# Attention scores of a decoder layer: bf16 six-term stacks against float32 row tiles

## The chip, the cores and the metric

One core of a Trainium2 chip runs the whole kernel in one launch. The metric is device time in microseconds (us) of one execution; lower is better. The engines are TensorE (PE; its weight loads are listed as PEld), VectorE (DVE), ScalarE (ACT), GpSimd (POOL) and SyncE (SP), which issues most DMAs.

## What is computed

A post-norm decoder layer on x (8 x 512 x 256, float32): self-attention with 16 heads of 16, cross-attention to a context of the same size with an added score bias, and a feed-forward layer of 8 experts of which each token takes 2.

```
Q, K, V = x @ wq + bq, x @ wk + bk, x @ wv + bv        # each reshaped to (B*16, 512, 16)
scores  = einsum('bqd,bkd->bqk', Q, K) / sqrt(16)
attn    = softmax(scores); ctx = einsum('bqk,bkd->bqd', attn, V)
out     = layernorm(ctx @ wo + bo + x) * gamma + beta
x       = layernorm(x + out)
x       = layernorm(x + cross_attention(x, context, bias))
x       = layernorm(x + mixture_of_experts(x))
```

The reshape is a plain one: a head is 32 consecutive tokens of 256 numbers read as 512 rows of 16. So 128 tokens hold four whole heads, and the first attention needs nothing from outside its 128 tokens.

## The kernel before

The 4096 tokens are 32 units of 128. The first phase is a software pipeline over units: iteration i works on unit i+3 in stage `front` (projections, q and k brought to their layout), i+2 in `peak` (scores with queries on partitions, whose row maximum is taken, and the keys and values of the cross-attention), i+1 in `row` (the 16 x 128 maxima turned into rows and moved by DMA beside the queries), i in `soft` (scores with keys on partitions, minus the maximum, and their exponential into `prob`), i-1 in `attn`, i-2 in `cross`, i-3 in `route`. Seven iterations (-3 to 3) are written out, 24 run in a loop of four per turn, and seven (28 to 34) are written out again. The second phase runs the experts over 71 tiles of sorted tokens, and a third normalises.

Each engine runs its own list of 16 slots k per iteration, in the order of the program, with semaphores between engines. In slot k TensorE issues one score matmul for `peak` into bank k % 2 of `pm` (L759) and one for `soft` into bank k % 2 of `pe` (L767), then perhaps value sums (L778, at k = 10 and k = 2), then `side(k)`. VectorE takes the maximum of one bank (L1154), then its side work. ScalarE runs `side(k)` first and then the exponential of one bank (L935). With two banks each, TensorE writes one while the other is read.

TensorE's side work by slot: k = 0 L632 (q and k projection), 1 L637 (v), 2 L643, 3 L664, 4 L670, 5 L652 (transposes of the value sums, after ScalarE's copy L846) and L678, 6 L685 (cross scores), 7 L659 (transposed maxima) and L692, 8 L703, 9 L708 (output projection, after ScalarE's copy L908), 10 L725 (transposes of the cross probabilities, after ScalarE's exponential L915), 11 L729 and L730, 14 L737 and 15 L742. ScalarE's side work: k = 4 L846, 8 L908, 10 L915, 11 L923 among others.

For float32 accuracy from bf16 matmuls, q and k are split into high, middle and low bf16 parts by ScalarE (L859, L860, L868, L869) and VectorE (L1044, L1087 to L1093) and laid out as six products of 16 rows, a stack of 96 rows. TensorE turns the stacks in four groups of eight transposes (L718, at k = 8, 11, 12, 13), and ScalarE copies each out of PSUM (L837, 1024 elements). Three more rows carry the three parts of the negated maximum (99 rows in L767). All four heads of a unit lie beside each other on the same partitions.

Of the kernel before, what the change touches and what calls it, by code (L numbers as in the profile page):

```python
# [14 lines left out]
P = 128  # L15
E = 256
# [11 lines left out]
TERMS = 6  # L28
KROWS = TERMS * D
VW = D + 1  # L30
OW = 32
NE = 8
# [61 lines left out]
def build_decoder(nc, a, out):  # L94

    ctx = ExitStack()
    with ctx:
# [45 lines left out]
        prob = carve(NJ * HEADS * S)  # L143
        vs = carve(4 * HEADS * NJ * VW).rearrange("p (u h w) -> p u h w", u=4, h=HEADS)
        carve(HEADS * NJ * S // 2 - 4 * HEADS * NJ * VW)
        qs = [carve(HEADS * S // 2).bitcast(BF16) for _ in range(4)]
# [3 lines left out]
        q32 = carve(3 * E, arena1)  # L150
        xq = carve(G * TERMS * D // 2, arena1).bitcast(BF16).rearrange("p (g a d) -> p g a d", g=G, a=TERMS)
        xk = carve(G * TERMS * D // 2, arena1).bitcast(BF16).rearrange("p (g a d) -> p g a d", g=G, a=TERMS)
# [3 lines left out]
        carve(4 * ET * FF - carved["b_arena1"], arena1)  # L156
        ks = [carve(HEADS * S // 2, arena1).bitcast(BF16) for _ in range(4)]
# [91 lines left out]
        mrow_t = pv[:, 1, 0:P // 2].bitcast(BF16)  # L249
# [14 lines left out]
        s_h = sem("high_parts")  # L264
        s_r = sem("first_rest")
        s_m = sem("middle_parts")
        s_rep = sem("parts_replicated")
        s_tr = sem("stack_transposed")
        s_stk = sem("stack_written")
# [3 lines left out]
        s_xm = sem("max_parts")  # L273
# [89 lines left out]
        NCONST = 16  # L363

        STACKS = [8, 11, 12, 13]
        SUMS = {10: (0, 1), 2: (2, 3)}
# [42 lines left out]
        def _(sp):  # L409
# [16 lines left out]
            def iteration(st_, _):  # L426
# [12 lines left out]
                if u.real():  # L439
                    sp.wait_ge(s_mrow, at(u.n + 1))  # L440
                    for t in range(3):
                        sp.dma_start(qs[u.r][KROWS + t:KROWS + t + 1, :].rearrange("o (m q) -> o m q", q=P),
                                     mrow[16 * t:16 * t + 16, :]).then_inc(s_mr[u.r], 16)
                u = st_["front"]
                if u.real():
                    sp.wait_ge(s_q32, at(2 * u.n + 2))
                    sp.nop(nofuse=True)
                    if not (u.among_first(4)):
                        sp.wait_ge(s_pv, at(4 * u.n - 12))
# [13 lines left out]
            def with_weights(st_, entry):  # L463
# [3 lines left out]
                if not soft.fixed():  # L467
                    return
                if soft.off == UNITS - 3:
                    sp.wait_ge(s_vt, UNITS)  # L470
                    sp.wait_ge(s_tr, 4 * UNITS)
                    for g in range(4):
                        sp.wait_ge(s_vs[g], 256 * UNITS // 4)
                    load_w1(0, 1, 2, 3)
                if soft.off == UNITS - 2:
                    sp.wait_ge(s_mxq, 16 * UNITS)
                    sp.wait_ge(s_qkt, 16 * (UNITS - 2))
                    load_w1(4)
                    load_w2(6)
                if soft.off == UNITS - 1:  # L480
                    sp.wait_ge(s_pv, 4 * UNITS - 3)
                    load_w2(0)
                    sp.wait_ge(s_pv, 4 * UNITS - 2)
                    load_w2(1)
                    sp.wait_ge(s_qkt, 16 * UNITS)
                    load_w1(5)
                    load_w2(7)
                if soft.off == UNITS:
                    sp.wait_ge(s_pv, 4 * UNITS - 1)
                    load_w2(2)  # L490
                    sp.wait_ge(s_pv, 4 * UNITS)
                    load_w2(3, 4)

            load_w1(6, 7)
            load_w2(5)
# [36 lines left out]
        def _(pool):  # L532
            for t, v in ((identf, 0.0), (identb, 0.0), (before, 1.0), (onesb, 1.0), (half, -0.5)):
                pool.memset(t[:], v).then_inc(s_k, 1)
            pool.memset(xv[:, :, D:VW], 1.0).then_inc(s_k, 1)
            pool.memset(pad[:], 0.0).then_inc(s_k, 1)
# [77 lines left out]
        def _(pe):  # L614
# [10 lines left out]
            def side(k, st_):  # L625
# [28 lines left out]
                if k == 7 and row.real():  # L654
                    if attn.real():
                        pe.wait_ge(s_c, at(attn.n + 1))
                    pe.wait_ge(s_xm, at(4 * row.n + 4))
                    pe.nop(nofuse=True)
                    nc.tensor.transpose(mrow_t[0:48, :], xm[:].rearrange("p a b -> p (a b)"), identb[:]).then_inc(s_mt, 1)  # L659
# [50 lines left out]
                if k in STACKS and front.real():  # L710
                    n, z = STACKS.index(k), k % 2
                    if n % 2 == 0:
                        pe.wait_ge(s_rep, at(2 * front.n + 1 + n // 2))
                    bank(z, s_stk, 4 * front.n + n + 1)
                    for t in range(8):
                        g = 8 * (n % 2) + t
                        group = 4 * (g % 4) + g // 4
                        last = nc.tensor.transpose(zb(z)[0:KROWS, t * P:t * P + P], (xq if n < 2 else xk)[:, group].rearrange("p a d -> p (a d)"),  # L718
                                                   identb[:])
                    last.then_inc(s_tr, 1)  # L720
# [23 lines left out]

            def iteration(st_, entry):
# [5 lines left out]
                for k in range(16):  # L751
                    hh, j = divmod(k, NJ)
                    q0 = hh * S
                    if peak.real():
                        if k == 0:
                            pe.wait_ge(s_stk, at(4 * peak.n + 4))
# [4 lines left out]
                    if soft.real():  # L761
                        if k == 0:
                            pe.wait_ge(s_mr[soft.r], at(48 * soft.b + 48))
# [549 lines left out]
```

## Time and profile before

| | |
|---|---|
| median of 3 runs | 1506.27 us (1505.92 to 1508.42) |
| profiled execution | 1507.75 us, its span 1506.0 us |
| TensorE busy | 1374.2 us (91%) |
| VectorE busy | 921.2 us (61%) |
| ScalarE busy | 767.7 us (51%) |
| mean granted TensorE clock | 0.963 of full |

All rows come from the profiled execution. Times of the timeline are from the start of its span. A matmul in float32 shows as two records, a float32 transpose or a bf16 matmul as one. Records of TensorE overlap each other at their ends, so the sum of their durations is more than the time they take.

### The profile page before, as it was taken

The numbers are of one execution on the slowest core, as the hardware profiler recorded it, in microseconds if no ns is written. First come the engines' busy times: TensorE is split into PE (matmuls) and PEld (weight loads), VectorE is DVE, ScalarE is ACT, GpSimd is POOL, SyncE is SP. The second block draws the span as 40 slices with busy tenths as digits, with TensorE's granted clock in tenths as the row PEclk, the third lists the DMA queues.
The fourth block names the chain that finished last, engine by engine and source line by source line (L and its number), as shares of the span: only waits on it lengthen the run. The fifth ranks groups of instructions, "written<-read, shape, count | busy, mean of one in ns | idle before, by whom it ended". The sixth has DMA issues, their size and how long they took to land.

```text
span 1506.0 us, 33301 instructions
## 1 busy us (share of the span) xinstructions
PE 1374.2 (91%) x8766; PEld 969.9 (64%) x8767; DVE 921.2 (61%) x2889; ACT 767.7 (51%) x1867; POOL 335.0 (22%) x333
## 2 busy tenths in 40 slices
PE   4899999998999999998999885799999999999990
PEld 2445555555554554555555443799999999999980
DVE  5777887887787887887888744333333333333325
ACT  2477676675675775766767661233333333333322
POOL 1001212112112121121121222333222322222222
PEclk8999999999999999999999997899999999999995
DMA  6111212112112111121121264222222222222216
GB/s 192 32 43 29 63 34 58 39 35 59 36 36 58 36 46 51 33 60 36 35 62 27 66 265 162 65 42 36 38 35 35 37 37 37 37 35 35 38 22 226
DMA packets 81970, 88.40 MB, mean 59 GB/s; under 512 B 35360, under 2 KB 70432, under 8 KB 79712
## 3 DMA queue, kind: packets, MB, share of 16 engines
q1 hardware_dynamic: 68112, 68.46, 15.4%
q0 software_dynamic: 13776, 19.09, 7.5%
q14 instruction: 61, 0.50, 0.1%
q8 instruction: 21, 0.34, 0.1%
HBM read 55.17 MB, written 27.47 MB: 55 GB/s over the span
## 4 chain that ended last, share of the span: by engine, by line
PE 75%; ACT 9%; DVE 6%; issue 6%; DMA 1%; SPq 1%; ACTq 0%; POOL 0%; DVEq 0%; POOLq 0%
PE p_pv L820 16%; PE p_pm L807 9%; PE p_pe L807 8%; PE p_pv L778 8%; PE p_pm L759 4%; PE p_pe L767 4%; PE p_pz L685 4%; PE p_pz L737 3%; PE p_pz L632 3%; ACT b_arena L935 3%; ACT b_arena L837 3%; PE p_pz L637 2%; PE p_pz L678 2%; PE p_pz L708 2%; DVE b_nmx L1154 2%
## 5 line engine op out<-in xcount | busy, mean ns | idle before, releaser
L1154 DVE TENSOR_REDUCE b_nmx<-p_pm 128x1 f32<-128x512 f32 x512 | 345.7, 686 | 58.2 <-PE p_pm L759 57.8
L935 ACT ACTIVATE b_arena<-p_pe 128x512 f32<-128x512 f32 x512 | 309.6, 608 | 85.4 <-PE p_pe L767 84.6
L820 PE MATMUL p_pv<-b_arena,b_kx 128*128 x1136 | 256.8, 379 | 0.0
L820 PEld LDWEIGHTS p_pv<-b_arena,b_kx 128*128 128x128 f32 x1136 | 210.8, 191 | 25.4
L603 POOL DMA_INDIRECT sums<-b_vx,b_kept x71 | 142.5, 2007 | 356.9 <-DVE b_vx L1226 321.3
L1226 DVE SCALAR_TENSOR_TENSOR b_vx<-p_pv,b_kept,b_bw 128x256 f32<-128x256 f32 x71 | 34.3, 484 | 305.8 <-PE p_pv L820 222.8
L759 PE MATMUL p_pm<-b_arena 96*128 96x512 bf16 x512 | 198.3, 387 | 14.1 <-DVE b_nmx L1154 10.1
L767 PE MATMUL p_pe<-b_arena 99*128 99x512 bf16 x512 | 196.4, 385 | 7.8 <-ACT b_arena L935 5.3
L554 POOL TENSOR_TENSOR b_rs<-b_ve,b_half 128x1 f32<-128x1 f32 x96 | 59.4, 619 | 582.5 <-DVE b_ve L988 581.8
L952 ACT ACTIVATE b_kx<-p_pm,b_b 128x128 f32<-128x128 f32 x288 | 82.0, 368 | 173.6 <-PE p_pm L807 173.6
L952 ACT ACTIVATE b_kx<-p_pe,b_b 128x128 f32<-128x128 f32 x280 | 79.8, 368 | 169.9 <-PE p_pe L807 169.9
L807 PE MATMUL p_pm<-b_x1t,b_arenaf 128*128 128x128 f32 x1152 | 135.8, 277 | 0.0
L837 ACT ACTIVATE b_arena<-p_pz 96x1024 bf16<-96x1024 bf16 x128 | 131.7, 1032 | 7.8 <-PE p_pz L718 7.8
L807 PEld LDWEIGHTS p_pm<-b_x1t,b_arenaf 128*128 128x128 f32 x1152 | 132.9, 194 | 0.1
L807 PE MATMUL p_pe<-b_x2t,b_arenaf 128*128 128x128 f32 x1120 | 130.8, 275 | 0.0
L778 PE MATMUL p_pv<-b_arena 128*17 128x512 f32 x1024 | 127.7, 618 | 0.7 <-ACT b_arena L935 0.7
L807 PEld LDWEIGHTS p_pe<-b_x2t,b_arenaf 128*128 128x128 f32 x1120 | 127.8, 192 | 0.0
L1208 DVE COPY b_arenaf<-b_arena 128x2048 f32 x71 | 87.4, 1231 | 40.8 <-issue 36.5
L767 PEld LDWEIGHTS p_pe<-b_arena 99*128 99x128 bf16 x512 | 50.8, 99 | 64.9 <-ACT b_arena L935 39.0
L718 PEld LDWEIGHTS p_pz<-b_identb,b_arena 128*96 128x96 bf16 x1024 | 72.0, 127 | 30.0 <-ACT b_arena L837 9.4
L718 PE MATMUL p_pz<-b_identb,b_arena 128*96 128x128 bf16 x1024 | 81.8, 225 | 5.2 <-DVE b_arena L1089 4.8
L577 POOL DMA_INDIRECT sorted_x<-b_pl,b_slot x64 | 65.2, 1018 | 90.3 <-DVE b_pl L1134 80.6
(166 smaller groups left out, 1858.4 us busy)
## 6 DMA issues: line engine op xcount, KB each, us to landing
b_arena<-in_w SPq DMA_DIRECT2D x16, 1024.0 KB, 9.3
b_xg<-sorted_x SPq DMA_DIRECT2D x71, 129.0 KB, 2.1
b_arena<-b_arena SPq DMA_DIRECT2D x512, 8.5 KB
b_phi<-in_phi SPq DMA_DIRECT2D x32, 256.0 KB, 3.3
b_arena<-in_xt SPq DMA_DIRECT2D x32, 128.0 KB, 2.4
b_arena<-in_ct SPq DMA_DIRECT2D x32, 128.0 KB, 2.6
b_xin<-in_x SPq DMA_DIRECT2D x32, 128.0 KB, 2.7
sums<-b_pl SPq DMA_DIRECT2D x32, 128.0 KB, 1.7
```

What stands on the lines that cost most here:

```text
L603: pool.indirect_dma_start(sums, bass.IndirectOffsetOnAxis(ap=kept[:, t.r, 1:2].bitcast(U32), axis=0), yo[:, t.r % 2, :], None, bounds_chec ...
L718: last = nc.tensor.transpose(zb(z)[0:KROWS, t * P:t * P + P], (xq if n < 2 else xk)[:, group].rearrange("p a d -> p (a d)"), identb[:])
L759: nc.tensor.matmul(pm[:, k % 2, :], qs[peak.r][0:KROWS, q0 + j * P:q0 + j * P + P], ks[peak.r][0:KROWS, q0:q0 + S], start=True, stop=True) ...
L767: nc.tensor.matmul(pe_[:, k % 2, :], ks[soft.r][0:KROWS + 3, h4 * S + j4 * P:h4 * S + j4 * P + P], qs[soft.r][0:KROWS + 3, h4 * S:h4 * S + ...
L778: last = nc.tensor.matmul(osum[OW * h:OW * h + VW, :], vs[:, u.r, h, jj * VW:jj * VW + VW], prob[:, (jj * HEADS + h) * S:(jj * HEADS + h + ...
L807: last = nc.tensor.matmul(hbank[:, c // 4, (c % 4) * P:(c % 4) * P + P], w1f[:, t.r % 2, e * FF + c * P:e * FF + c * P + P], xT[:, e, :], ...
L820: last = nc.tensor.matmul(pv[:, o.r % 2, 0:E], hidden[o.r % 2][:, c * P:c * P + P], arena2[:, bass.ds(expert * (FC * E) + c * E, E)], star ...
L837: act.activation(o, zb(z)[0:KROWS, :].rearrange("p (g h s) -> p g h s", g=8, h=HEADS), ACT.Copy).then_inc(s_stk, 1)
L935: act.activation(prob[:, c0:c0 + S], pe_[:, k % 2, :], ACT.Exp, scale=0.25).then_inc(s_exp, 1)
L952: last = act.activation(hidden[t.r % 2][:, c * P:c * P + P], (pm, pe_)[t.r % 2][:, c // 4, (c % 4) * P:(c % 4) * P + P], ACT.Gelu, bias=b1 ...
L1154: dve.tensor_reduce(nmx[:, peak.r % 2, k:k + 1], pm[:, k % 2, :], AX.X, ALU.max, negate=True).then_inc(s_red, 1)
L1208: dve.tensor_copy(w1f[:, n.r % 2, :], w1[:, bass.ds(expert * (ET * FF), ET * FF)]).then_inc(s_fw, 1)
```

## The change

Queries and keys stay float32. VectorE adds the bias into a layout of 32 columns per group (16 or 17 used) and turns q and k with two block transposes (32 x 32 blocks), which puts head h of a unit on partitions 32h to 32h+15. The maximum is one float32 row on partition 32h+16, against a row of ones. So each head's scores are a matmul of 16 or 17 rows on a row tile of its own.

There are 8 steps, one at each even k. A step issues four float32 matmuls on the four row tiles: two heads for `peak` into both banks of `pm`, the two other heads for `soft` into both banks of `pe`. VectorE then takes the maximum of both banks in one instruction and ScalarE the exponential of both in one. ScalarE does it ahead of `side(k)`. The value sums move from (0, 1) at k = 10 to 0 at k = 10 and 1 at k = 12. The stacks, their copies and the split maxima are gone; four row DMAs replace three; the expert weights are loaded into other free places, six of 16 MB in the first written-out iterations and 10 MB late.

TensorE:

```diff
-        SUMS = {10: (0, 1), 2: (2, 3)}
+        SUMS = {10: (0,), 12: (1,), 2: (2, 3)}
...
+            def scores(step, peak, soft):
+                j, pair = divmod(step, 2)
+                if peak.real():
+                    if step == 0:
+                        pe.wait_ge(s_qkt_t, at(peak.n + 1))
+                    if not (peak.first() and step == 0):
+                        pe.wait_ge(s_red, at(8 * peak.n + step))
+                if soft.real():
+                    if step == 0:
+                        pe.wait_ge(s_mr[soft.r], at(64 * soft.b + 64))
+                    if not (soft.first() and step == 0):
+                        pe.wait_ge(s_exp, at(8 * soft.n + step))
+                for i in range(2):
+                    if peak.real():
+                        r0 = RT * (2 * pair + i)
+                        nc.tensor.matmul(pm[:, i, :], qt[peak.r][r0:r0 + D, j * P:j * P + P], kt[peak.r][r0:r0 + D, :],
+                                         start=True, stop=True).then_inc(s_mxq, 1)
+                    if soft.real():
+                        r0 = RT * (2 - 2 * pair + i)
+                        nc.tensor.matmul(pe_[:, i, :], kt[soft.r][r0:r0 + D + 1, j * P:j * P + P], qt[soft.r][r0:r0 + D + 1, :],
+                                         start=True, stop=True).then_inc(s_qkt, 1)
...
                 for k in range(16):
...
+                    if k % 2 == 0:
+                        scores(k // 2, peak, soft)
```

ScalarE:

```diff
                 for k in range(16):
+                    if k % 2 == 0 and soft.real():
+                        j, pair = divmod(k // 2, 2)
+                        c0 = (j * HEADS + 2 - 2 * pair) * S
+                        if pair == 0 and not soft.first():
+                            act.wait_ge(s_pv, at(16 * soft.n - 12 + 4 * j))
+                        act.wait_ge(s_qkt, at(16 * soft.n + k + 2))
+                        act.activation(prob[:, c0:c0 + 2 * S], pe_[:, :, :].rearrange("p a s -> p (a s)"), ACT.Exp, scale=0.25).then_inc(s_exp, 1)
                     side(k, st_)
-                    if soft.real():
-                        j, h = divmod(k, HEADS)
-                        c0 = (j * HEADS + h) * S
-                        if h == 0 and not soft.first():
-                            act.wait_ge(s_pv, at(4 * soft.n - 3 + j))
-                        act.wait_ge(s_qkt, at(16 * soft.n + k + 1))
-                        act.activation(prob[:, c0:c0 + S], pe_[:, k % 2, :], ACT.Exp, scale=0.25).then_inc(s_exp, 1)
```

VectorE:

```diff
-            for g in range(4):
-                dve.memset(ks[g][KROWS:KROWS + 3, :], 1.0).then_inc(s_k, 1)
...
                 if k == 1 and front.real():
                     dve.wait_ge(s_pqk, at(front.n + 1))
-                    dve.tensor_tensor(q32[:, 0:2 * E], pz[:, 0, :], bqkv[:, 0:2 * E], ALU.add).then_inc(s_q32, 1)
+                    for t in range(2):
+                        o = qk[:, G * t:G * t + G, 0:D].rearrange("p (j g) d -> p g j d", j=NJ)
+                        x, y = (v.rearrange("p (g j d) -> p g j d", j=NJ, d=D) for v in (pz[:, 0, t * E:t * E + E], bqkv[:, t * E:t * E + E]))
+                        last = dve.tensor_tensor(o, x, y, ALU.add)
+                    last.then_inc(s_q32, 1)
...
+                if k == 3 and front.real():
+                    dve.wait_ge(s_q32, at(2 * front.n + 1))
+                    if not front.among_first(4):
+                        dve.wait_ge(s_qkt, at(16 * front.n - 48))
+                    for t, dst in ((0, qt), (1, kt)):
+                        last = dve.transpose(dst[front.r], qk[:, G * t:G * t + G, :].rearrange("p a w -> p (a w)"))
+                    last.then_inc(s_qkt_t, 1)
...
-                    if peak.real():
-                        dve.wait_ge(s_mxq, at(16 * peak.n + k + 1))
-                        dve.tensor_reduce(nmx[:, peak.r % 2, k:k + 1], pm[:, k % 2, :], AX.X, ALU.max, negate=True).then_inc(s_red, 1)
+                    if k % 2 == 0 and peak.real():
+                        j, pair = divmod(k // 2, 2)
+                        dve.wait_ge(s_mxq, at(16 * peak.n + k + 2))
+                        c0 = 2 * NJ * pair + j
+                        dve.tensor_reduce(nmx[:, peak.r % 2, c0:c0 + NJ + 1:NJ], pm[:, :, :], AX.X, ALU.max, negate=True).then_inc(s_red, 1)
```

## Rows read from the trace of the kernel before

**Rows 1.** The page, part 1: busy us, share of the span, instructions.

```profile
PE 1374.2 (91%) x8766; PEld 969.9 (64%) x8767; DVE 921.2 (61%) x2889; ACT 767.7 (51%) x1867; POOL 335.0 (22%) x333
```

**Rows 2.** Windows: stretch, length, busy us of each engine, TensorE clock, DMA.

```profile
600.00:626.10 26.10, 25.45 (x167) 14.80 (x163) 21.39 (x69) 18.47 (x40) 5.29 (x7) 1.00 0.16 41
```

**Rows 3.** Timeline of TensorE in a steady iteration: start us, length us.

```profile
603.50 0.65 PE L652 MATMUL p_pv<-b_identf,b_ot 128*128 128x128 f32 x4 [0.27 <-ACT b_ot L846]
603.99 1.06 PE L678 MATMUL p_pz<-b_arena,b_arenaf 128*128 128x128 f32 x8
605.33 1.88 PE L685 MATMUL p_pz<-b_kx,b_qxt 128*128 x4
607.04 0.38 PE L759 MATMUL p_pm<-b_arena 96*128 96x512 bf16 x1
607.26 0.38 PE L767 MATMUL p_pe<-b_arena 99*128 99x512 bf16 x1
607.57 0.24 PE L659 MATMUL p_pv<-b_identb,b_xm 128*48 128x128 bf16 x1
...
609.00 0.63 PE L718 MATMUL p_pz<-b_identb,b_arena 128*96 128x128 bf16 x8
...
609.90 1.03 PE L708 MATMUL p_pz<-b_arenaf,b_cxt 128*128 128x256 f32 x4
...
610.99 0.38 PE L767 MATMUL p_pe<-b_arena 99*128 99x512 bf16 x1
611.30 1.91 PE L778 MATMUL p_pv<-b_arena 128*17 128x512 f32 x16
613.14 0.66 PE L725 MATMUL p_pz<-b_identf,b_arenaf 128*128 128x128 f32 x4
...
629.67 0.65 PE L652 MATMUL p_pv<-b_identf,b_ot 128*128 128x128 f32 x4 [0.17 <-ACT b_ot L846]
```

**Rows 4.** Timeline of ScalarE in the same iteration.

```profile
602.67 0.61 ACT L846 ACTIVATE b_ot<-p_pv 128x512 f32<-128x512 f32 x1
...
608.58 0.75 ACT L908 ACTIVATE b_cxt<-p_pz 64x256 f32<-64x256 f32 x2
...
611.33 0.72 ACT L915 ACTIVATE b_arenaf<-b_arenaf,b_nmx 128x512 f32<-128x512 f32 x1
611.94 0.20 ACT L915 ACTIVATION_READ_ACCUMULATOR b_arenaf<-b_arenaf,b_nmx 128x1 f32 x1
```

**Rows 5.** Groups by line and form: busy us, mean ns, idle before them.

```profile
L1154 DVE TENSOR_REDUCE b_nmx<-p_pm 128x1 f32<-128x512 f32 x512 | 345.7, 686 | 58.2 <-PE p_pm L759 57.8
L837 ACT ACTIVATE b_arena<-p_pz 96x1024 bf16<-96x1024 bf16 x128 | 131.7, 1032 | 7.8 <-PE p_pz L718 7.8
L1030 DVE TENSOR_TENSOR b_arena<-p_pz,b_arena 128x256 f32<-128x256 f32 x32 | 13.3, 416 | 2.5 <-DMA b_arena<-b_arena 2.2 <-PE p_pz L637 0.3
```

**Rows 6.** Line L778: duration in ns, shortest, median and longest.

```profile
L778 PE MATMUL p_pv<-b_arena x1024: 592/593/1062, 72.9 to 900.0; 128*17 128x512 f32 x171
```

**Rows 7.** Timeline of the start, SyncE, VectorE and TensorE.

```profile
1.25 0.42 SPq L420 DMA_DIRECT2D b_arena<-in_bqkv  x1
...
7.71 1.76 DVE L971 MEMSET b_arena<- 3x2048 bf16 x1 [0.38 <-issue]
...
11.11 3.75 PE L632 MATMUL p_pz<-b_arena 128*128 128x512 f32 x4 [11.11 <-POOL b_before L547]
...
25.54 0.61 PE L759 MATMUL p_pm<-b_arena 96*128 96x512 bf16 x1 [1.17 <-ACT b_arena L837]
```

**Rows 8.** DMA issues: size, us from issue to landing.

```profile
b_arena<-in_bqkv SPq DMA_DIRECT2D x1, 384.0 KB, 6.2
```

**Rows 9.** Timeline of TensorE where iterations 4, 28, 30 and 32 begin.

```profile
153.35 0.38 PE L759 MATMUL p_pm<-b_arena 96*128 96x512 bf16 x1
...
808.37 0.38 PE L759 MATMUL p_pm<-b_arena 96*128 96x512 bf16 x1
...
860.39 0.60 PE L767 MATMUL p_pe<-b_arena 99*128 99x512 bf16 x2
...
898.70 0.62 PE L778 MATMUL p_pv<-b_arena 128*17 128x512 f32 x4 [0.69 <-ACT b_arena L935]
```

More of the change, by code:

```diff
@@ L143, in build_decoder @@
         prob = carve(NJ * HEADS * S)
+        qt, kt = zip(*[(carve(S), carve(S)) for _ in range(4)])
         vs = carve(4 * HEADS * NJ * VW).rearrange("p (u h w) -> p u h w", u=4, h=HEADS)
[L145 to L146 removed]
         w2 = arena2[:, :].rearrange("p (e c n) -> p e c n", e=NE, c=FC)
@@ L468, in with_weights @@
                     return
+                if 0 <= soft.off < 4:
+                    load_w1(3 + soft.off)
+                if soft.off == 3:
+                    load_w1(7)
+                    load_w2(7)
                 if soft.off == UNITS - 3:
                     sp.wait_ge(s_vt, UNITS)
-                    sp.wait_ge(s_tr, 4 * UNITS)
+                    sp.wait_ge(s_qkt_t, UNITS)
                     for g in range(4):
                         sp.wait_ge(s_vs[g], 256 * UNITS // 4)
-                    load_w1(0, 1, 2, 3)
+                    load_w1(0, 1, 2)
                 if soft.off == UNITS - 2:
-                    sp.wait_ge(s_mxq, 16 * UNITS)
                     sp.wait_ge(s_qkt, 16 * (UNITS - 2))
-                    load_w1(4)
-                    load_w2(6)
[L480 to L495, printed above, removed]
+                    load_w2(4)
+                if soft.off == UNITS - 1:
+                    sp.wait_ge(s_qkt, 16 * UNITS)
+                    load_w2(5)
+                    for e in range(2):
+                        sp.wait_ge(s_pv, 16 * UNITS - 12 + 4 * e)
+                        load_w2(e)
+                if soft.off == UNITS:
+                    for e in range(2, NJ):
+                        sp.wait_ge(s_pv, 16 * UNITS - 12 + 4 * e)
+                        load_w2(e)
+                    load_w2(6)
             sp.dma_start(b1[:].rearrange("p (e c) -> p e c", e=NE), a["b1"]).then_inc(s_b, 16)
@@ L709, in side @@
                     last.then_inc(s_o, 1)
[L710 to L720, printed above, removed]
                 if k == 10 and cross.real():
@@ L849, in side @@
                     if not row.first():
-                        act.wait_ge(s_mr[row.plus(-1).r], at(48 * row.plus(-1).b + 48))
-                    act.activation(mrow[0:48, :], mrow_t[0:48, :], ACT.Copy).then_inc(s_mrow, 1)
+                        act.wait_ge(s_mr[row.plus(-1).r], at(64 * row.plus(-1).b + 64))
+                    act.activation(mrow[0:16, :], mrow_t[0:16, :], ACT.Copy).then_inc(s_mrow, 1)
                 if k == 3 and route.real():
@@ L854, in side @@
                     act.activation(pl[:, route.r % 2, 1, 0:E], pl[:, route.r % 2, 0, 0:E], ACT.Copy).then_inc(s_pl2, 1)
-                if k == 3 and front.real():
-                    act.wait_ge(s_q32, at(2 * front.n + 1))
-                    if not front.first():
-                        act.wait_ge(s_tr, at(4 * front.n))
-                    act.activation(xq[:, :, 0, :], q32[:, 0:E].rearrange("p (g d) -> p g d", g=G), ACT.Copy)
-                    act.activation(xk[:, :, 0, :], q32[:, E:2 * E].rearrange("p (g d) -> p g d", g=G), ACT.Copy).then_inc(s_h, 1)
                 if k == 2 and cross.real():
@@ L1039, in prompt @@
                     dve.tensor_scalar(pl[:, g, 0, 0:E], y2[:], mv[:, 2, 0:1], rs[:, 2:3], ALU.subtract, ALU.mult).then_inc(s_x2, 1)
-                if k == 5 and front.real():
-                    dve.wait_ge(s_h, at(front.n + 1))
-                    for t, h in ((0, xq[:, :, 0, :]), (1, xk[:, :, 0, :])):
-                        q = groups(q32[:, t * E:t * E + E])
-                        last = dve.tensor_tensor(q, q, h, ALU.subtract)
-                    last.then_inc(s_r, 1)
                 if k == 6 and attn.real():
```

105 lines of the change are left out of this document (20 added, 85 removed).

## Prediction

> **What bounds the kernel now.** I read the busy lines first, then a steady iteration by windows, by groups and on the timelines of TensorE and ScalarE, last the start and the iteration boundaries. TensorE is busy 91% of the span [rows 1]; in a window as long as a steady iteration it is busy 25.45 of 26.10 us at full clock (1.00), VectorE 21.39, ScalarE 18.47 [rows 2]. Its order is written by hand and it waits in it: an iteration is TensorE's queue plus its waits. L652 comes again after 26.17 us [rows 3]. A record there overlaps the next by 0.16 us (two score records of 0.38 stand 0.22 apart), so I take 0.16 off the end of each TensorE row and call the rest its held time: 32 score records hold 7.0 us, the four groups of L718 transposes 4 x 0.47 = 1.9 [rows 3]. Waits are small now: L652 has 0.27 us behind ScalarE's copy L846. L708 has none behind L908, and L725 none behind L915, since ScalarE makes these copies ahead of the exponential of the same slot [rows 3, 4].
>
> **What is removed.** The bf16 score matmuls (7.0 us of TensorE) and the L718 transposes (1.9); on ScalarE four L837 copies of 1.03 [rows 5] and four small ones; on VectorE the splitting of q and k and of the maxima. ScalarE and VectorE have idle time already [rows 2], so only TensorE's 8.9 us count.
>
> **What is added on TensorE.** Eight steps (0 to 7, at k = 0, 2, ... 14), each of four float32 matmuls on four row tiles. Nothing here runs on row tiles. The nearest row is L778: float32, 512 columns, four column tiles, 16 records in 1.91 us [rows 3], each 0.59 [rows 6]: four waves of four records, 0.44 apart. Eight matmuls give these 16 records, so a step's four give two waves: the step holds TensorE 0.86 us, and its last result is there after 0.44 + 0.59 = 1.03. Bounds: this, and one after another (8 x 0.44 = 3.5 us); I take the first, the same type and length. A change of tiling costs about 0.09 on the way in (L659 and L778 start 0.31 after L767, not 0.22) and 0.10 on the way out (L778 holds 1.75, L725 starts 1.84 after it) [rows 3]. There are 15 more per iteration: 1.4 us.
>
> **The lost double buffer.** A step fills both banks of pm and pe; the next waits for the whole maximum and the whole exponential. L837 reads 1024 elements in 1.03 us, so the exponential of 1024 is 1.03. From 256 to 512 elements VectorE goes from 0.416 (L1030) to 0.686 (L1154), so 1024 cost 0.686 + 0.54 = 1.22 (bounds: L837's 1.03 and twice L1154, 1.37) [rows 5]. With 0.04 and 0.06 us for the signals, steps are at least 1.03 + 0.04 + 1.22 + 0.06 = 2.35 us apart, 2.16 without a maximum.
>
> **The moved exponential.** ScalarE now runs the exponential of slot k before its side work of slot k. So each copy of an even k stands behind an exponential whose scores TensorE was only just given, and TensorE waits for the copy. From the step's start: the exponential ends at 2.10, the next activation starts at 2.0. At k = 4, L846 (0.61) ends at 2.6, and L652, due at 1.85, starts at 2.72. At k = 8, L908 (0.75) ends at 2.75, and L708, due at 1.32, starts at 2.8. At k = 10, L915 (0.72, readout 0.20) ends at 2.9, and L725, due at 2.0, starts at 2.95 [rows 4]. That is 0.87 + 1.48 + 0.95 = 3.3 us; behind these waits stand L678, the next steps and all that follows in TensorE's queue.
>
> **The sum of an iteration**, step to step in us, from [rows 3] less 0.16 (L632 has L685's form, L637 and L742 have L708's, L737 is twice L708's):
> 0: 0.96 + 1.72 + 0.87 + 0.09 = 3.65.
> 1: 0.95 + L778 1.72 + 0.10 + four small transposes 0.49 + 0.09 = 3.35.
> 2: 2.72 + L652 0.49 + L678 0.90 + 0.09 = 4.20.
> 3: 0.96 + L685 1.72 + L659 0.31 + four transposes 0.46 + 0.09 = 3.54.
> 4: 2.80 + L708 0.87 + 0.09 = 3.76.
> 5: 2.95 + L725 0.50 + small 0.15 = 3.60.
> 6: half of L778, 1.9, so the distance: 2.35.
> 7: 0.96 + 1.74 + 0.87 + 0.09 = 3.66.
> Together 28.11 against 26.1: +2.01. VectorE keeps up. Its two block transposes of 128x512 are in no row; bounds 0.42 (L1030) and 1.37 each; I take 0.69, L1154's length; they lie behind step 2, which lasts 4.2. Were that cover gone, they would cost 1.4. SP issues a fourth row transfer ahead of its 16 value moves; both are due only in the next iteration: nothing.
>
> **Start.** Four memsets of the ks rows (1.76 us each, the last from 7.71) hold back GpSimd's masks and so TensorE until 11.11; they go. Then the bias load decides, issued at 1.25 [rows 7] and landed 6.2 later [rows 8]; with the loads behind it I take 8.0. The first score matmul stands at 25.54 [rows 7]. Now: L632 and L637 4.8 us at half clock, v added and q, k turned 1.7: 14.5, so -11.0. With maxima only, an iteration pays the distances: 3.65 + 7 x 2.35 = 20.1 (21 for the first), so 21 + 20.1 + 20.1, then 23.8, 27.9 and 28.1 as stages join: 141.0. From 25.54 to 153.35 [rows 7, 9] there are 127.8: +13.2. Start: +2.2.
>
> **The rest.** 24 iterations lie between 153.35 and 808.37 [rows 9]; their pauses at the turns of the loop stay: 24 x 2.01 = +48.2. Two more to 860.39: 28.1 + 26.8 against 52.0, +2.9. Two without maxima before 898.70, 38.3 us [rows 9], become 2.16 + 3.35 + 3.3 + 3.54 + 3.76 + 3.6 + 2.16 + 2.8 = 24.7 and 24.2: +10.6. Then only the order of weight loads changes (10 MB late instead of 13): 0. Sum: 2.2 + 48.2 + 2.9 + 10.6 = +63.9. The profiled execution took 1507.75 us (span 1506.0), the runs' median is 0.1% below, 1506.27: 1570.
>
> **Rivals.** (1) *The row tiles' weight loads queue.* A float32 load of 128 columns with its matmul goes every 0.11 us (L678: eight in 1.06) [rows 3], and L778 loads only 17 columns. If four loads queue, the last matmul starts 0.33 us later, in TensorE's queue and in both chains: 0.33 x 8 x 30 iterations = +79, 1649. For it: no row shows wide loads side by side. Against: the four use different partitions. Its far end, no overlap at all, is +2.6 us a step, +620.
> The Trainium skill, "TensorE: Matmul & The Clock Gate", section "Part 3: Packing small matmuls — row/col tiling", gives four row tiles of 32 rows and 512 columns a measured speed-up of 3.07, not 4. An estimate by it: 3.44 / 3.07 = 1.12 us a step, +62, 1632. No row here shows row tiles.
> (2) *The copies don't wait, queue time decides* (the other side). Steps 2, 4, 5 would be 3.33, 2.35 and 2.54, the iteration 24.8: -1.3 x 24 = -31, the start -6, the last four iterations 0: 1470. It decides once an iteration's waits fall below 1.3 us. For it: ScalarE loses over 4 us of work. Against: an exponential can't start before 1.07, whatever its load.
> (3) *Tiling changes are free on row tiles and a third of the copies' wait is covered*: 4 steps x 0.19 + 1.0 = 1.8 us less, x 30 = -54: 1516.
>
> **Chances and range.** Forecast (own range 1544 to 1598) 0.52; (1) 0.20; (3) 0.14, a little of it no change; (2) 0.14. No change means within 0.2%, about what a measurement of this kernel can tell. Faster 0.14, same 0.03, slower 0.83. The range 1512 to 1655 leaves out (2) and the far end of (1).
>
> **What would show it.** In the changed profile: score records in waves of four, 0.44 apart (else rival 1); the maximum at 1.22, the exponential at 1.03; L652, L708 and L725 after waits on ScalarE of 3.3 us together; steady iterations of 28.1; the first score matmul at 14.5; iterations without maxima of 24.5. It would be wrong if the waves lay further apart, if 17 float32 rows took one wave, or if the clock fell below 1.00 in the longer waits.

## The result and the profile after

The change made the kernel slower: 1740.21 us (median of 4 runs, 1725.75 to 1751.36) against 1506.86 us for the kernel before on the same chip, 1.154 times (95% interval 1.145 to 1.163). Forecast were 1570 us and a range of 1512 to 1655: the sign was right, the time is 170 us off and outside the range. The profiled execution has a span of 1749.4 us. L734 and L738 are now the score matmuls (before L759 and L767), L759 the value sums, L1097 the maximum, L894 the exponential, L1033 the block transposes, and L616, L636, L669, L692, L698 are what L632, L652, L685, L708 and L725 were.

The page, part 1 and the clock line of part 2 (mean granted clock in 40 equal slices, in tenths):

```profile
PE 1551.3 (89%) x8766; PEld 947.0 (54%) x8767; DVE 868.1 (50%) x2341; ACT 612.4 (35%) x1355; POOL 334.9 (19%) x336
...
PEclk7576889987789799879988889688999999999995
```

ScalarE and VectorE lost work, as meant; TensorE gained 177 us of busy time against [rows 1], on the same number of instructions. The clock line gives the greater part of the reason: more than half of the slices ahead of the experts' stage stand at 5 to 8 tenths.

Windows of one iteration each, and of the two iterations that have maxima but no exponentials yet:

```profile
518.80:548.40 29.60, 26.09 (x168) 12.55 (x164) 20.80 (x57) 13.69 (x24) 5.32 (x8) 1.00 0.10 28
548.40:584.50 36.10, 33.92 (x168) 15.38 (x164) 21.50 (x58) 13.70 (x24) 5.80 (x8) 0.76 0.16 46
...
16.90:50.80 33.90, 23.74 (x53) 8.83 (x53) 12.35 (x16) 1.91 (x3) 0.93 (x2) 0.60 0.12 31
50.80:81.40 30.60, 24.14 (x59) 8.94 (x57) 12.62 (x14) 0.89 (x3) 0.00 (x0) 0.56 0.10 27
```

Against 26.10 us in [rows 2] an iteration takes 29.6 us where the granted clock is 1.00 throughout, and 30 to 40 us where it is not; only 5 of the loop's 24 ran at full clock from end to end. The same matmuls take 33.92 us of TensorE in the one window and 26.09 in the other.

TensorE in the iteration at full clock (start us, length us, in brackets the wait before it; the waves hold four records each, of which one stands):

```profile
518.79 1.98 PE L616 MATMUL p_pz<-b_arena 128*128 128x512 f32 x4
520.61 1.03 PE L621 MATMUL p_pz<-b_arena 128*128 128x256 f32 x4
521.57 0.69 PE L734 MATMUL p_pm<-b_arena 16*128 16x512 f32 x1
...
522.10 0.59 PE L734 MATMUL p_pm<-b_arena 16*128 16x512 f32 x1
...
522.64 1.91 PE L759 MATMUL p_pv<-b_arena 128*17 128x512 f32 x16
...
528.00 0.65 PE L636 MATMUL p_pv<-b_identf,b_ot 128*128 128x128 f32 x4 [0.70 <-ACT b_ot L818]
...
536.01 1.13 PE L692 MATMUL p_pz<-b_arenaf,b_cxt 128*128 128x256 f32 x4 [1.33 <-ACT b_cxt L868]
...
540.21 0.65 PE L698 MATMUL p_pz<-b_identf,b_arenaf 128*128 128x128 f32 x4 [1.01 <-ACT b_arenaf L875]
...
543.42 0.69 PE L734 MATMUL p_pm<-b_arena 16*128 16x512 f32 x1 [0.48 <-DVE b_nmx L1097]
```

ScalarE beside it:

```profile
534.28 1.02 ACT L894 ACTIVATE b_arena<-p_pe 128x1024 f32<-128x1024 f32 x1 [1.35 <-PE p_pe L738]
535.21 0.75 ACT L868 ACTIVATE b_cxt<-p_pz 64x256 f32<-64x256 f32 x2
```

The four score matmuls of a step do run together, in two waves. The copy L868 stands behind an exponential that itself waited 1.35 us for this step's scores, and L692 waits for the copy: what [rows 4] showed with the copies ahead of the exponential is turned round. The new forms, by groups:

```profile
L1097 DVE TENSOR_REDUCE b_nmx<-p_pm 128x2 f32<-128x1024 f32 x256 | 313.8, 1226 | 255.0 <-PE p_pm L734 254.8
L1033 DVE STREAM_TRANSPOSE b_arena<-b_arena 128x512 f32<-128x512 f32 x64 | 41.4, 685 | 0.0
...
L894 ACT ACTIVATE b_arena<-p_pe 128x1024 f32<-128x1024 f32 x256 | 262.2, 1024 | 554.3 <-PE p_pe L738 554.3
```

And the start:

```profile
8.30 3.75 PE L616 MATMUL p_pz<-b_arena 128*128 128x512 f32 x4 [8.30 <-DMA b_arena<-in_ct]
...
15.24 1.13 PE L734 MATMUL p_pm<-b_arena 16*128 16x512 f32 x4 [1.73 <-DVE b_arena L1033]
...
27.03 2.08 PE L734 MATMUL p_pm<-b_arena 16*128 16x512 f32 x4 [4.74 <-DVE b_nmx L1097]
...
34.47 2.07 PE L734 MATMUL p_pm<-b_arena 16*128 16x512 f32 x4 [1.35 <-DVE b_nmx L1097]
37.90 2.08 PE L734 MATMUL p_pm<-b_arena 16*128 16x512 f32 x4 [1.35 <-DVE b_nmx L1097]
```

VectorE beside it, and the granted clock (column with 1.00 and 0.50) ahead of 26.7 us and behind it:

```profile
25.41 0.42 DVE L992 TENSOR_TENSOR b_arena<-p_pz,b_arena 128x256 f32<-128x256 f32 x1 [4.26 <-DMA b_arena<-b_arena]
25.76 1.22 DVE L1097 TENSOR_REDUCE b_nmx<-p_pm 128x2 f32<-128x1024 f32 x1
```

```profile
20.00:26.70 6.70, 2.29 (x9) 0.87 (x7) 2.04 (x4) 0.00 (x0) 0.00 (x0) 1.00 0.18 50
26.80:50.80 24.00, 18.36 (x41) 6.50 (x41) 9.45 (x12) 1.91 (x3) 0.00 (x0) 0.50 0.07 17
```

The first scores stand 10.3 us earlier than in [rows 7]. Then the gain goes. The second maximum (step 1) stands behind the addition of the value bias of the next unit (L992), which waits 4.26 us for the DMAs that move the values of the first. With one pair of banks TensorE waits with it, 4.74 us, and in this wait the clock falls to half. At half clock a step is 2.08 us of matmuls and 1.35 us of waiting for the maximum, one behind the other, 3.43 us. Measured at the first matmul of an iteration (L616, before L632), iteration 4 begins at 213.5 us (before 153.8), iteration 28 at 1021.2 (808.8), and the experts' first L787 at 1194.0 (before, L807, 951.0). So of 243 us of span, 60 arise before iteration 4, 153 in 24 iterations, 31 behind them, and none in the experts.

### The profile page after: what moved, and what is told of

It is laid out like the page before. It is cut to its first block, busy times and chain, and to the rows that moved or that the text cites. A ratio compares the mean times of both kernels' runs of the same rounds, so it can differ in the third digit from the quotient of the medians.

```text
span 1749.4 us, 31096 instructions
## 1 busy us (share of the span) xinstructions
PE 1551.3 (89%) x8766; PEld 947.0 (54%) x8767; DVE 868.1 (50%) x2341; ACT 612.4 (35%) x1355; POOL 334.9 (19%) x336
## 4 chain that ended last, share of the span: by engine, by line
PE 80%; issue 7%; DVE 5%; ACT 5%; DMA 1%; SPq 1%; POOL 0%; ACTq 0%; DVEq 0%; POOLq 0%
PE p_pm L734 19%; PE p_pv L800 14%; PE p_pm L787 7%; PE p_pe L787 7%; PE p_pv L759 6%; PE p_pz L710 5%; PE p_pz L669 4%; PE p_pz L616 3%; PE p_pz L692 2%; DVE b_nmx L1097 2%; PE p_pe L738 2%; PE p_pz L698 2%; PE p_pz L715 2%; PE p_pz L662 2%; ACT b_cxt L868 1%
## 5 line engine op out<-in xcount | busy, mean ns | idle before, releaser
L894 ACT ACTIVATE b_arena<-p_pe 128x1024 f32<-128x1024 f32 x256 | 262.2, 1024 | 554.3 <-PE p_pe L738 554.3
L1097 DVE TENSOR_REDUCE b_nmx<-p_pm 128x2 f32<-128x1024 f32 x256 | 313.8, 1226 | 255.0 <-PE p_pm L734 254.8
L734 PE MATMUL p_pm<-b_arena 16*128 16x512 f32 x1024 | 355.4, 772 | 32.9 <-DVE b_nmx L1097 31.2
L738 PE MATMUL p_pe<-b_arena 17*128 17x512 f32 x1024 | 346.9, 755 | 2.6 <-ACT b_arena L894 2.6
L759 PE MATMUL p_pv<-b_arena 128*17 128x512 f32 x1024 | 170.8, 770 | 0.0
L734 PEld LDWEIGHTS p_pm<-b_arena 16*128 16x128 f32 x1024 | 92.0, 215 | 145.5 <-DVE b_nmx L1097 52.0
L787 PE MATMUL p_pm<-b_x1t,b_arenaf 128*128 128x128 f32 x1152 | 136.2, 277 | 0.0
L787 PEld LDWEIGHTS p_pm<-b_x1t,b_arenaf 128*128 128x128 f32 x1152 | 133.4, 194 | 0.1
L787 PE MATMUL p_pe<-b_x2t,b_arenaf 128*128 128x128 f32 x1120 | 130.8, 275 | 0.0
L787 PEld LDWEIGHTS p_pe<-b_x2t,b_arenaf 128*128 128x128 f32 x1120 | 127.8, 192 | 0.0
L738 PEld LDWEIGHTS p_pe<-b_arena 17*128 17x128 f32 x1024 | 90.2, 211 | 10.3 <-ACT b_arena L894 6.9
L710 PE MATMUL p_pz<-b_vx,b_arenaf 128*128 (+1 forms) x256 | 90.0, 512 | 1.5 <-ACT b_arenaf L883 1.5
L759 PEld LDWEIGHTS p_pv<-b_arena 128*17 128x17 f32 x1024 | 21.8, 103 | 125.2 <-issue 125.2
```

The source lines that it names most:

```text
L710: last = nc.tensor.matmul(pz[:, 0, 0:E], p5t[:, j, :], vx[:, bass.ds(par * (QB * E) + j * E, E)], start=j == 0, stop=j == QB - 1)
L734: nc.tensor.matmul(pm[:, i, :], qt[peak.r][r0:r0 + D, j * P:j * P + P], kt[peak.r][r0:r0 + D, :], start=True, stop=True).then_inc(s_mxq, 1)
L738: nc.tensor.matmul(pe_[:, i, :], kt[soft.r][r0:r0 + D + 1, j * P:j * P + P], qt[soft.r][r0:r0 + D + 1, :], start=True, stop=True).then_inc ...
L759: nc.tensor.matmul(osum[OW * h:OW * h + VW, :], vs[:, u.r, h, jj * VW:jj * VW + VW], prob[:, (jj * HEADS + h) * S:(jj * HEADS + h + 1) * S ...
L787: last = nc.tensor.matmul(hbank[:, c // 4, (c % 4) * P:(c % 4) * P + P], w1f[:, t.r % 2, e * FF + c * P:e * FF + c * P + P], xT[:, e, :], ...
L894: act.activation(prob[:, c0:c0 + 2 * S], pe_[:, :, :].rearrange("p a s -> p (a s)"), ACT.Exp, scale=0.25).then_inc(s_exp, 1)
```

## Experiments

Below, *time at half clock* is 2 x (1 - mean granted clock) x span, since 1.2 GHz is half of the 2.4 GHz that a granted clock of 1.00 stands for. It is 111 us for the kernel before (0.963 over 1506.0) and 455 us after (0.870 over 1749.4). It is taken from the profiled run; the other runs of the changed kernel come to 386 to 432 us. Expectations below name 71 us for the kernel before, which leaves out the experts' stage, and 75 us for before_single_buffers; by the measure used here the two have 111 and 163 us. Two theories: **W**, TensorE's waits bring the clock down; **R**, score matmuls that use 16 and 17 of a tile's 32 rows do.

**copies_first** undoes the moved exponential alone.

```
                 for k in range(16):
+                    side(k, st_)
                     if k % 2 == 0 and soft.real():
                         ...
                         act.activation(prob[...], pe_[...], ACT.Exp, scale=0.25).then_inc(s_exp, 1)
-                    side(k, st_)
```

> The changed kernel with ScalarE's side work of a slot ahead of its exponential again, as in the kernel before. The changed kernel has 29.56 us in a steady iteration at full clock and takes 1740; in many of its iterations TensorE's clock is at half for 7 to 17 us. Both theories: the waits before L636, L692 and L698 (0.8, 1.3 and about 0.9 us) go, a steady iteration at full clock comes to about 26.8. Theory W (TensorE's waits bring the clock down): with the waits gone the clock returns to at least 0.95 over the span, and the time to about 1500 to 1540. Theory R (score matmuls of 16 and 17 rows bring it down, whatever the waits): the clock stays near 0.87 and the time falls only to about 1640 to 1680.

1602.56 us (ratio 1.061, 1.057 to 1.065), 138 us less than the changed kernel. Its iteration at full clock is 27.70 us, time at half clock 222 us. The time lies between what W and what R expected. So the copies' waits cost 1.9 us an iteration and much of the clock: in the 24 iterations of the loop the time at half clock is 24 us, not 232; of the rest 85 us lie ahead of iteration 4 and 41 in the experts' stage. The waits of an iteration did not all go: one of 1.17 us for the exponential, and two of 0.29 and 0.47 us for the maximum, took their place.

**rows_32** undoes nothing in the schedule: the score matmuls take all 32 rows of their tile, of which the rows added hold zeros.

```
-  qt[peak.r][r0:r0 + D, j * P:j * P + P], kt[peak.r][r0:r0 + D, :]
+  qt[peak.r][r0:r0 + RT, j * P:j * P + P], kt[peak.r][r0:r0 + RT, :]
-  kt[soft.r][r0:r0 + D + 1, j * P:j * P + P], qt[soft.r][r0:r0 + D + 1, :]
+  kt[soft.r][r0:r0 + RT, j * P:j * P + P], qt[soft.r][r0:r0 + RT, :]
```

> The changed kernel with all 32 rows of each row tile given to the score matmuls; the added rows are zeros, so the result is the same. Nothing else changes. Theory R: more rows in use raise the granted clock, from 0.87 to 0.93 or more, and the time falls by 60 us or more. Theory W: the waits are the same, so clock (0.86 to 0.89) and time (1725 to 1751) stay. Both: the waves stay 0.53 us apart, a full-clock iteration stays at 29.6.

1654.64 us (1.098, 1.095 to 1.101): 86 us less. An iteration at full clock, its waits included, takes as long as in the changed kernel:

```profile
280.00:309.50 29.50, 26.06 (x168) 12.52 (x164) 20.74 (x56) 13.68 (x24) 5.32 (x8) 1.00 0.15 45
```

but the time at half clock is 158 us, not 455 (all runs: 158 to 185 against 386 to 455). In the loop the waits alone do not bring the clock down; it takes the few rows. The added rows hold zeros, so it is the rows that the matmul names that count here; they do so though they hold nothing. W as the whole cause fell here.

**before_single_buffers** and **before_exp_first** put one disadvantage each into the kernel before: TensorE waits for the newest maximum and exponential (`k - 1` becomes `k` in both waits), or ScalarE runs the exponential ahead of its side work.

> The kernel before with TensorE waiting for the newest maximum and the newest exponential in every slot, so that the two banks of each no longer overlap; its matmuls are the same (bf16, 96 and 99 rows, whole array). TensorE then waits in most slots with short side work. Theory W: the clock falls below 0.93, as in the changed kernel. Theory R: the clock stays at 0.95 or more though TensorE waits more, and the time rises only by the waits, to about 1620.

> The kernel before with only ScalarE's order changed: the exponential of a slot ahead of the slot's side work. It gives the moved exponential by itself. The copies L846, L908 and L915 then stand behind a 0.6 us exponential whose scores take 0.4 us: expected about 0.5 to 0.7 us of TensorE wait at each of L652, L708 and L725, an iteration of about 27.6 for 26.1, 1550 us. Theory W expects the clock a little under 0.96 too; theory R leaves it at 0.96.

One run each. Single buffers: 1670.20 us, an iteration of 30.3 us at full clock, waits of 114.5 us for L1154 and 51.4 us for L935 in the whole run, and 163 us at half clock. That is more waiting than in the changed kernel, on matmuls of 96 and 99 rows, and in the loop the clock holds: 20 us at half clock there, as in the kernel before. It does not hold in the start. The two iterations with maxima alone, in this kernel (first two lines) and in the kernel before:

```profile
25.90:51.30 25.40, 19.02 (x68) 10.40 (x67) 14.06 (x27) 6.15 (x10) 0.00 (x0) 0.61 0.11 28
51.30:75.10 23.80, 17.30 (x72) 9.74 (x72) 15.17 (x33) 6.42 (x11) 0.00 (x0) 0.67 0.04 7
...
25.90:42.40 16.50, 13.23 (x69) 7.29 (x69) 13.09 (x29) 5.93 (x10) 0.00 (x0) 0.91 0.11 27
42.40:59.00 16.60, 13.46 (x71) 7.84 (x70) 14.11 (x32) 6.20 (x11) 0.00 (x0) 0.90 0.09 22
```

So in this stage the waits bring the clock down by themselves, on wide matmuls too. The run is 50 us longer than the 1620 that R allowed for the waits. Exponential first: 1546.23 us, an iteration of 27.5 us, 102 us at half clock.

**copies_first_rows_32** joins the first two.

> The changed kernel with both edits together: ScalarE's side work ahead of the exponential, and score matmuls on all 32 rows of their tile (the rows added hold zeros; q and k keep their values). If the half clock needs score matmuls on 16 and 17 rows (theory R), it goes back to what rows_32 showed, under 100 us, with the steady iteration at the 27.7 us of copies_first: 24 loop iterations and the others at +1.6 us or a little more, about 1565 to 1575 us. If what is left of the half clock in copies_first comes from TensorE's remaining waits (theory W), the time stays near 1600 us.

1572.48 us (1.042, 1.039 to 1.045), 27.70 us an iteration, 148 us at half clock. The time is R's; the time at half clock went to rows_32's, as R said.

**before_narrow** and **before_single_narrow** ask for R in the old form of matmul, bf16 and not tiled: `0:KROWS` and `0:KROWS + 3` become `0:D` in the four score operands.

> The kernel before with every score matmul on the first 16 rows of its stacks (the high parts alone; the correcting terms and the maximum's rows are left out), everything else as it is: instructions, durations and waits stay. If matmuls on few rows bring the clock down by themselves, the half clock grows from 71 to over 150 us and the time to 1550 us or more; if they do it only together with waits of TensorE, the clock and the 1507 us stay.

> before_single_buffers with every score matmul on the first 16 rows of its stacks (same terms left out). With 96 and 99 rows that kernel took 1670 us at a mean clock of 0.951 and 75 us of half clock. If few rows and waits together bring the clock down, the half clock passes 200 us and the time 1730 us; if rows do not matter for a matmul of this form, 1670 us and 75 us stay.

1641.85 and 2022.56 us. The mean clocks, over the span:

```profile
core 0: 1640.1 us, clock 0.917
```

```profile
core 0: 2020.8 us, clock 0.777
```

272 and 901 us at half clock, against 111 and 163 us with 96 and 99 rows. In before_single_narrow no loop iteration ran at full clock; the shortest are like the first of these windows, most like the second:

```profile
484.40:521.90 37.50, 35.40 (x165) 16.02 (x164) 22.85 (x74) 19.35 (x40) 5.44 (x8) 0.82 0.12 33
696.80:741.20 44.40, 41.91 (x164) 18.65 (x163) 22.20 (x72) 19.54 (x40) 5.28 (x7) 0.69 0.09 27
```

before_narrow held a surprise beside the clock: its iterations at full clock are longer than 26.1 us as well.

```profile
650.90:679.45 28.55, 28.55 (x164) 13.52 (x163) 22.48 (x74) 18.73 (x40) 5.28 (x7) 1.00 0.15 44
301.00:345.80 44.80, 42.73 (x164) 17.96 (x163) 22.64 (x74) 19.39 (x40) 5.28 (x7) 0.66 0.10 30
```

TensorE has no gap at all there, and each pair of score matmuls costs more beside its neighbours:

```profile
650.92 1.98 PE L632 MATMUL p_pz<-b_arena 128*128 128x512 f32 x4
652.84 0.38 PE L759 MATMUL p_pm<-b_arena 16*128 16x512 bf16 x1
653.06 0.37 PE L767 MATMUL p_pe<-b_arena 16*128 16x512 bf16 x1
653.37 1.13 PE L637 MATMUL p_pz<-b_arena 128*128 128x256 f32 x4
```

L632 holds 1.92 us where L685, the same form, holds 1.71 in [rows 3], and L767 holds 0.31 where L759 ahead of it holds 0.22. That is 0.3 us for this pair and 0.19 us on the average of the 16 pairs (28.55 less the 25.45 us busy in [rows 2]). The kernel asks for no tiles here, and yet the cost is much like that of a change of tiling; that it is one is not shown.

**half_max** takes copies_first_rows_32 and each maximum over half its columns, `pm[:, :, 0:S // 2]`.

> copies_first_rows_32 with each maximum taken over the first 256 columns of both banks alone (512 elements in place of 1024; half of each maximum is left out). It measures what the length of the reduction is worth: TensorE waited for it 49 us in copies_first. If the maximum sets the distance of the steps, the steady iteration falls from 27.7 to about 26.4 us and the time by 30 to 50 us; if the exponential of 1024 elements is as late (1.02 us against 1.23), less than 15 us comes back.

1542.73 us, 30 us less, just under the 30 to 50 of the first theory; an iteration of 27.08, not 26.4. TensorE's waits for L1097 fell from 49.8 to 11.8 us in the run, those for the exponential rose from 33.8 to 49.3: in the loop the two chains are nearly level. At full clock it gave 0.61 x 24 = 15 us there, half of the 30.

**order** moves three operations, guided by the waits that copies_first_rows_32 had left. TensorE's and ScalarE's timelines there:

```profile
582.73 0.69 PE L734 MATMUL p_pm<-b_arena 32*128 32x512 f32 x1 [1.17 <-ACT b_arena L895]
...
595.38 0.69 PE L734 MATMUL p_pm<-b_arena 32*128 32x512 f32 x1 [0.29 <-DVE b_nmx L1097]
...
597.98 0.69 PE L734 MATMUL p_pm<-b_arena 32*128 32x512 f32 x1 [0.47 <-DVE b_nmx L1097]
```

```profile
581.38 0.38 ACT L831 ACTIVATE b_x1t<-p_pz 128x256 f32<-128x256 f32 x1 [4.32 <-PE p_pz L627]
581.66 1.02 ACT L895 ACTIVATE b_arena<-p_pe 128x1024 f32<-128x1024 f32 x1
```

In slot 2 it is the copy that waits 4.32 us, for a transpose that TensorE issues behind the value sums, and the exponential stands behind it.

```
ScalarE:  if k != 2: side(k, st_)   ...exponential...   if k == 2: side(k, st_)
VectorE:  y1 = pz + xb of slot 10: from ahead of the maximum to behind it
TensorE:  cross values (ct x wvx): from slot 15 to slot 13
```

> copies_first_rows_32 with three operations moved: in slot 2 the exponential goes ahead of ScalarE's copy (there the copy waits for a transpose behind the value sums, and TensorE waited 1.17 us for the exponential), VectorE's addition to the attention output goes behind the maximum of slot 10 (0.29 us), and the matmuls of the cross-attention values move from slot 15 to slot 13, between two steps that lay too close (0.47 us). The waits of an iteration of 27.70 us sum to 1.93 us, so 25.8 to 26.2 us are left and the time falls by 24 times 1.6 and some of the unrolled ones: about 1530 us. Rival: the waits come back at other steps, as they did when the copies were moved; then over 27 us an iteration and over 1555 us.

1531.32 us (one run). An iteration takes 25.93 us, and its timeline has no wait left:

```profile
560.10:586.00 25.90, 25.82 (x168) 12.30 (x164) 20.46 (x57) 13.93 (x24) 5.31 (x8) 1.00 0.16 47
```

**both_ends** adds to it that the steps alternate between the two pairs of banks where one pair is unused.

```
+  pk = pe_ if not soft.real() and step % 2 else pm
+  sf = pm if not peak.real() and step % 2 else pe_
```

In these iterations TensorE then waits for the maximum or exponential of the step before the last, not of the last.

> order, and in the two iterations without exponentials the steps alternate between the two pairs of score banks, as they do in the two without maxima, so that a step's matmuls run beside the maximum (exponential) before it. Those two ahead of the loop took 33.7 and 26.5 us against 16.5 and 16.6 us in the kernel before; a step there was 3.43 us, 2.08 us of matmuls at half clock and 1.35 us of waiting. If the waiting was the cost, they fall to about 20 and 18 us and the last two by some 6 us together: 1500 us, at or below the kernel before. If TensorE stays at half clock there, the pair's 2.1 us set the step and under 12 us come back.

1502.80 us (5 runs) against 1508.54: ratio 0.9962, interval 0.9948 to 0.9975. The two iterations with maxima alone took 21.4 and 19.4 us, not 34 and 31:

```profile
27.26 2.08 PE L743 MATMUL p_pe<-b_arena 32*128 32x512 f32 x4
28.91 2.07 PE L743 MATMUL p_pm<-b_arena 32*128 32x512 f32 x4
30.69 2.08 PE L743 MATMUL p_pe<-b_arena 32*128 32x512 f32 x4
```

Even at half clock the steps now follow each other 1.65 to 1.8 us apart. This version is faster than the changed kernel by 237 us and faster than the kernel before by 0.4%. By the profiled spans (1495.4 against 1506.0; it was the fastest of its runs) it is 1.5 us behind at iteration 4, gains 12.3 us in 24 iterations and 0.3 us up to the experts.

**both_ends_narrow** is the same with 16 and 17 rows.

> both_ends with the score matmuls on 16 and 17 rows of their tiles, as in the changed kernel. The waits of TensorE are nearly gone here. If the half clock needs few rows and waits together, it stays within 30 us of both_ends and the time within 15 us. If few rows bring it down by themselves, as before_narrow showed for one tile, the half clock grows by 80 to 200 us and the time by 40 to 100 us.

1508.69 us (one run) and 133 us at half clock, 6 us and 22 us more than both_ends. The few rows that cost 86 us in the changed kernel cost almost nothing where TensorE seldom waits. For matmuls on row tiles R alone fell here, as W alone had in rows_32.

**half_columns** measures a wave: both_ends with all score matmuls over 256 columns (half of each score tile is left out).

> both_ends with every score matmul over 256 columns in place of 512 (half of each score tile is left out; maxima and exponentials keep their size). In both_ends the second wave of a step starts 0.53 us after the first, where two full-width records of L616 lie 0.43 us apart. If the 0.10 us are a fixed price of a wave (theory fixed), the second wave comes 0.31 to 0.33 us after the first here; if a row tile streams its columns more slowly (theory rate), 0.26 to 0.27 us. The iteration then falls from 25.93 us by at most 8 x 2 x 0.21 = 3.4 us; as the maximum of 1024 (1.23 us) and the short steps begin to wait for each other, rather 1.5 to 3 us.

```profile
479.59 0.48 PE L743 MATMUL p_pm<-b_arena 32*128 32x256 f32 x1
...
479.91 0.37 PE L743 MATMUL p_pm<-b_arena 32*128 32x256 f32 x1
...
480.24 1.98 PE L669 MATMUL p_pz<-b_kx,b_qxt 128*128 x4
```

The second wave comes 0.32 us after the first: 0.21 for 256 columns and 0.10 that do not shrink. An iteration is 23.85 us, the run 1438.11 us.

Time at half clock, all together, of the profiled run and in brackets of all runs where there were several:

| TensorE's waits | 16 or 17 rows | 32, or 96 and 99 rows |
|---|---|---|
| after, as it is | 455 us (386 to 455) | 158 us (rows_32; 158 to 185) |
| copies first | 222 us (184 to 222) | 148 us (125 to 148) |
| both_ends | 133 us | 111 us (111 to 120) |
| kernel before, single buffers | 901 us | 163 us |
| kernel before | 272 us | 111 us (96 to 121) |

Down the right column waits add at most 52 us of half clock. Down the left they add 322 and 629. So the two together cost far more than each by itself. But the last line says that few rows can cost without waits: TensorE's waits sum to 67 us in before_narrow and to 69 us in both_ends_narrow, and the one has 272 us at half clock, the other 133. Some 40 us in every cell belong to the experts' stage, which no edit touches.

## Why the prediction was wrong

**What was right.** TensorE's queue plus its waits is the iteration. L692, L636 and L698 wait on ScalarE as worked out: 1.33, 0.70 and 1.01 us, 3.04 together against 3.3. The maximum takes 1.226 us (forecast 1.22), the exponential 1.024 (1.03), a block transpose 0.685 (0.69), which step 2 hides. TensorE begins at 8.3 us (8.0) and the first scores at 15.2 (14.5). The experts' stage is unchanged.

**The step that failed: the clock.** Every term of the loop was taken at full clock, and in the start every term but the first projection. A fall "below 1.00 in the longer waits" stands among what would make the forecast wrong, with no price and in no rival. The window of [rows 2] gave no warning, since it comes from an iteration at full clock with few waits; the mean granted clock of 0.963 did say that the kernel before spends 111 us at half clock. After the change it is 455 us. The runs put the price in two places. First, 86 us by the rows: 1740.2 less 1654.6 us of rows_32. Second, in the iterations with maxima alone: forecast 21 and 20.1 us from a distance of 2.35 us a step, measured 33.9 and 30.7, since at half clock a step's matmuls take 2.08 us instead of 1.13. Here wide rows help little (34.1 and 27.3 us in rows_32), and before_single_buffers shows the same fall with 96 rows. In the first of the two stand also the 4.74 us of TensorE behind a maximum that waited for DMAs, which the forecast of 21 us did not have. Iteration 4 of rows_32 begins 37 us later than before, not 2.2.

**Two terms too small: a step's held time and its signals.** The waves lie 0.53 us apart, not 0.44, so a step holds TensorE 1.07 us where 0.86 and 0.10 for leaving were counted; and a full-width group behind a step (L616, L669) holds 1.82 us where [rows 3] give 1.71. Going in costs the 0.09 us foreseen. The nearest row had been L778, which loads 17 columns of weights in column tiles; half_columns shows the difference as a fixed 0.10 us a wave. The signals were taken as 0.04 and 0.06 us. Measured, the maximum starts 0.11 us behind the last of a step's four matmuls, the exponential 0.14 us, and TensorE goes on about 0.12 us behind the maximum. Step 6 shows it:

```profile
541.37 0.59 PE L734 MATMUL p_pm<-b_arena 16*128 16x512 f32 x1
...
542.07 1.23 DVE L1097 TENSOR_REDUCE b_nmx<-p_pm 128x2 f32<-128x1024 f32 x1 [1.32 <-PE p_pm L734]
```

Its last `peak` matmul ends 1.14 us behind the step's start at 540.82, the maximum 2.48 us behind it, and the next step starts at 543.42: 2.60 us, not 2.35. From step to step the distances are 3.85, 3.50, 4.40, 3.53, 4.07, 3.75, 2.60 and 3.86 us, together 29.56 where the forecast had 28.11: 1.45 x 24 = 35 us. The 0.31 us too much at step 4 are the later last matmul, the slower signal to the exponential that L868 stands behind, and 0.11 us of the step itself. The Trainium skill, "TensorE: Matmul & The Clock Gate", section "Part 3: Packing small matmuls — row/col tiling", gives 3.07 times for four row tiles; an estimate by it was 1.12 us a step. The trace has 1.07 us, 3.44 / 1.07 = 3.2 times, so the page's figure was nearer than the row I chose.

**The sum.** Above 1570 us stand 170: 86 by the rows; about 35 before iteration 4 (37.2 less 2.2); 35 in the loop (rows_32: +83.6 us against 48.2); 6 behind it (+19.9 against 13.5). Of the 8 us left 5 are the distance of rows_32's median to its profiled run and 1.5 that of the kernel before.

**The rivals.** Rival 1, weight loads that queue, named the right place but 0.33 us a step where 0.11 came; the four matmuls start within 0.02 us of each other. Its 1649 us is near rows_32's 1655 us by chance. Rival 2, copies that don't wait, was wrong for this kernel, and yet it is what order builds by hand: 25.93 us an iteration, against its 24.8. Rival 3 has nothing for it: changes of tiling are not free, and of the copies' wait of 3.3 us 0.3 were covered, not a third.

The way back, step by step from 1740.2 to 1502.8 us, 4 us more than the change had lost: few rows 86 us, copies behind the exponential 82 (1654.6 to 1572.5), three operations in poor places 41 (to 1531.3, one run), single banks at both ends 29 (to 1502.8). That the order of undoing matters is plain from the table: with narrow rows the copies are worth 138 us. What is not settled is which property of a matmul on few rows the clock follows. With much the same waits before_narrow, which has 16 rows in use at a time, spends 272 us at half clock, both_ends_narrow, with 66, 133 us, and both_ends, with 128, 111 us. That would fit the rows in use at a time, but before_narrow differs in type and tiling too.

## What to carry to other kernels

When a change makes TensorE wait more, or gives its matmuls fewer rows, price the clock as well as the wait: 16 and 17 rows cost 86 us beside 32 where each iteration held 3.5 us of waits, and 6 us where it held none; padding the contraction with rows of zeros cost no TensorE time (29.56 us an iteration either way). When double buffers are given up, the order of the small operations on the other engines has to be made again, slot by slot, from TensorE's waits: ask of each whether the copy or the exponential can start first. And look at the ramp at both ends by itself; the banks of a stage that is not yet running are free there.

## What the runs showed of the hardware

- The granted clock went with the rows that the matmuls name and with TensorE's waits, and the two together cost most. With 96 and 99 rows, 166 us of waits on L1154 and L935 (before_single_buffers) left 163 us at half clock; the same kernel with 16 rows had 901 us. Rows that hold zeros count (rows_32: 158 us against 455).
- Waits alone brought the clock down too, in the two iterations with maxima alone: 0.61 and 0.67 in before_single_buffers, 0.91 and 0.90 in the kernel before.
- Four float32 row-tiled matmuls of 512 columns hold TensorE 1.07 us, two hold the same (1.13 us from first start to last end, four records, at 15.24 us). Two of them at 1.2 GHz take 2.08 us from start to end (at 27.03 us). A wave costs 0.10 us beside its columns.
- A reader starts later behind several matmuls than behind one: 0.04 us behind one (kernel before, L1154 and L935), 0.07 us behind two (changed kernel, maxima alone), 0.11 us (the maximum) and 0.14 us (the exponential) behind four. These are medians of the changed kernel's and the kernel before's whole traces.
- A pair of bf16 matmuls on 16 rows among full ones makes the group ahead of it 0.1 to 0.2 us longer and holds 0.09 us more itself.
- VectorE turns 128x512 float32 in blocks of 32x32 in 0.685 us, the time of a maximum over as many elements.
